# Causal mask of the running maximum added by TensorE, per-tile selectors, and values stored two token tiles at a time

## The diff under test

The mask is added in PSUM by a matmul with the identity, so one reduction a head takes the place of reduction, sum and second reduction; in a masked fill both reductions are released after the mask matmuls rather than after each fill. `dmx` becomes a plain copy of 16x128, and `selh` has one selector a query block, so 8 matmuls of 128 columns replace 2 of 512. V of two token tiles is laid side by side in one `vst`, stored once for every second tile in runs of 520 bytes instead of 260, with no second buffer: the first evacuation of the next pair of tiles waits for the store.

```diff
             self.gjobs += [(n, cc) for cc in range(4)]
         elif kind == "Q":
             self.now(("QS", n))
-        elif kind == "V" and u[3] == 2:
+        elif kind == "V" and u[3] == 2 and u[2] % 2:
             self.now(("VS", 4 * u[1] + u[2]))
         if kind in ("O", "F"):
             self.at(1, "A", n)
...
     dbf = place("dbf", [128, 2, 512], BF16)
     khat = place("khat", [128, NPAIR, 128], F32)
     qst = place("qst", [128, 512], BF16)
-    vst = place("vst", [128, 2, NPAIR, 2, 65], BF16)
+    vst = place("vst", [128, NPAIR, 2, 2, 65], BF16)
     st1 = sb_at
     for i in range(1, 4):
         xst.append(place(f"xst{i}", [128, D], F32, att0 + 8192 * (i - 1)))
...
                     n = UPOS[("V", gt // 4, gt % 4, 2)]
                     sp.wait_ge(evB[n % 2].sem, n // 2 + 1)
                     _inc(sp.dma_start(
-                        d_v[:, :, 130 * gt:130 * (gt + 1)].rearrange("r p e -> p r e"),
-                        vst[:, gt % 2].rearrange("p r h d -> p r (h d)")), sVS[gt % 2], 16)
+                        d_v[:, :, 130 * (gt - 1):130 * (gt + 1)].rearrange("r p e -> p r e"),
+                        vst[:].rearrange("p r b h d -> p r (b h d)")), sVS, 16)
                 elif kind == "WS":
                     u = e[1]
                     i = XUSES[u][1]
...
                 return t.matmul(m_ps[:, h, 0:width], qb[64 * h:64 * h + 64, a % NQ, 128 * s:128 * s + 128],
                                 kring[64 * h:64 * h + 64, x % NK, 0:width], start=True, stop=True)
+            def add_masks(f):
+
+                plain = sch.fills[f][3]
+                for h in (1, 0):
+                    _inc(t.matmul(m_ps[:, h, plain:plain + 256], ident[:], maskq[:], start=False, stop=True,
+                                  skip_group_check=True), tM)
+
             t.wait_ge(sIdent.sem, 16)
             t.wait_ge(vInit.sem, 1)
             t.wait_ge(pInit.sem, 2)
...
                     if a > 0:
                         t.wait_ge(aE.sem, 2 * sch.step0[a])
                     else:
-                        t.wait_ge(sMask.sem, 64)
+                        t.wait_ge(sMask.sem, 48)
                     for h in range(2):
-                        last = t.matmul(s_ps[:, h, :], selh[:, h, :], dmx[:].rearrange("r s q -> r (s q)"),
-                                        start=True, stop=True)
+                        for s in range(4):
+                            last = t.matmul(s_ps[:, h, 128 * s:128 * s + 128], selh[:, s, h, :], dmx[:],
+                                            start=True, stop=True)
                     _inc(last, tI)
                 elif kind == "MT":
                     a = e[1]
...
                         if f > 0:
                             t.wait_ge(vM.sem, 2 * f - 1)
                         fill_waits(f)
-                        _inc(fill(f, 1), tM)
+                        first = fill(f, 1)
+                        if not sch.fills[f][4]:
+                            _inc(first, tM)
                     if c > 0:
                         t.wait_ge(aE.sem, 2 * k)
                     _inc(score(k, 1), tS)
...
                             t.wait_ge(vM.sem, 2 * f)
                         if f == sch.fill0[sch.fills[f][0]]:
                             t.wait_ge(vD.sem, sch.fills[f][0])
-                        _inc(fill(f, 0), tM)
+                        second = fill(f, 0)
+                        if sch.fills[f][4]:
+                            add_masks(f)
+                        else:
+                            _inc(second, tM)
                 elif kind == "M":
                     f, alone = e[1:]
                     if not alone:
...
                     if f > 0 and f == sch.fill0[sch.fills[f][0]]:
                         t.wait_ge(vD.sem, sch.fills[f][0])
                     fill_waits(f)
-                    _inc(fill(f, 1), tM)
-                    _inc(fill(f, 0), tM)
+                    first = fill(f, 1)
+                    second = fill(f, 0)
+                    if sch.fills[f][4]:
+                        if f < sch.fill0[1]:
+                            t.wait_ge(sMask.sem, 48)
+                        add_masks(f)
+                    else:
+                        _inc(first, tM)
+                        _inc(second, tM)
                 elif kind == "PV":
                     k = e[1]
                     a, c = sch.steps[k]
...
                     if e[1] >= NV:
                         a_.wait_ge(tP.sem, sch.last_step(e[1] - NV) + 1)
                     if p >= 2 * (a // NPAIR):
-                        for s2 in range(2):
-                            a_.wait_ge(sVS[s2].sem, 16 * 2 * (p + 1))
+                        a_.wait_ge(sVS.sem, 16 * 2 * (p + 1))
                     _inc(a_.dma_start(vring[:, s, :], d_v[a % NPAIR][:, 520 * p:520 * (p + 1)]), sV[s], 16)
                 elif kind == "QL":
                     a = e[1]
...
                     elif u[0] == "V":
                         g, tt, kd = u[1:]
                         gt = 4 * g + tt
-                        if gt > 1 and kd == 0:
-                            a_.wait_ge(sVS[gt % 2].sem, 16 * (gt // 2))
+                        if gt > 1 and gt % 2 == 0 and kd == 0:
+                            a_.wait_ge(sVS.sem, 16 * (gt // 2))
                         elif gt == 0 and kd == 0:
                             a_.wait_ge(vInit.sem, 1)
                         if kd == 0:
-                            _inc(a_.activation(vst[:, gt % 2, 2:6, :, 0:64],
+                            _inc(a_.activation(vst[:, 2:6, gt % 2, :, 0:64],
                                                bank[:].rearrange("p (r h d) -> p r h d", h=2, d=64), AF.Copy), evB[n % 2])
                         elif kd == 1:
-                            _inc(a_.activation(vst[:, gt % 2, 6:10, :, 0:64],
+                            _inc(a_.activation(vst[:, 6:10, gt % 2, :, 0:64],
                                                bank[:].rearrange("p (r h d) -> p r h d", h=2, d=64), AF.Copy), evB[n % 2])
                         else:
-                            a_.activation(vst[:, gt % 2, 10:12, :, 0:64],
+                            a_.activation(vst[:, 10:12, gt % 2, :, 0:64],
                                           bank[:, 0:256].rearrange("p (r h d) -> p r h d", h=2, d=64), AF.Copy)
-                            _inc(a_.activation(vst[:, gt % 2, 0:2, :, 0:64],
+                            _inc(a_.activation(vst[:, 0:2, gt % 2, :, 0:64],
                                                bank[:, 256:512].rearrange("p (r h d) -> p r h d", h=2, d=64), AF.Copy),
                                  evB[n % 2])
                     elif u[0] in ("O", "F"):
...
                 elif kind == "M":
                     f = e[1]
                     a, s, p, plain, masked = sch.fills[f]
-                    if f == 0:
-                        v.wait_ge(sMask.sem, 64)
+                    width = plain + (256 if masked else 0)
                     for i, h in enumerate((1, 0)):
                         v.wait_ge(tM.sem, 2 * f + 1 + i)
-                        if plain:
-                            inst = v.tensor_reduce(mpart[:, 4 * h + s, p:p + 1], m_ps[:, h, 0:plain], AX.X, ALU.max)
-                        if masked:
-                            settle()
-                            inst = v.tensor_tensor(mm[:, h, :], m_ps[:, h, plain:plain + 256], maskq[:], ALU.add)
-                        _inc(inst, vM)
-                    if masked:
-                        v.wait_ge(vM.sem, 2 * f + 2)
-                        chain(v.tensor_reduce(mpart[:, s:8:4, 8:9], mm[:], AX.X, ALU.max))
+                        _inc(v.tensor_reduce(mpart[:, 4 * h + s, p:p + 1], m_ps[:, h, 0:width], AX.X, ALU.max), vM)
                 elif kind == "MF":
                     a = e[1]
                     v.wait_ge(vM.sem, 2 * sch.fill0[a + 1])
...
                     v.wait_ge(tT.sem, a + 1)
                     if a > 0:
                         v.wait_ge(tI.sem, a)
-                    _inc(v.tensor_tensor(dmx[:], m_ps[:, 0, :].bitcast(BF16)[0:16, 0:128].unsqueeze(1).to_broadcast([16, 4, 128]),
-                                         sel[:].unsqueeze(2).to_broadcast([16, 4, 128]), ALU.mult), vD)
+                    _inc(v.tensor_copy(dmx[:], m_ps[:, 0, :].bitcast(BF16)[0:16, 0:128]), vD)
                 elif kind == "D3":
                     a = e[1]
                     v.wait_ge(sD1.sem, 16 * (a + 1))
...
     return out
+def _select():
+
+    m = np.zeros((16, 4, 2, 128), np.float32)
+    for r in range(16):
+        m[r, r % 4, (r % 8) // 4, :] = 1.0
+    return m.reshape(16, 1024).astype(BFNP)
+
+
 _NC_CACHE = {}
```

More of the change, by code:

```diff
@@ L564, in build_nc @@
     mask_d = din("maskq", [128, 256], BF16)
-    sel_d = din("sel", [16, 4])
-    selh_d = din("selh", [16, 256], BF16)
+    selh_d = din("selh", [16, 1024], BF16)
     flag_d = din("oflag", [128, 1])
@@ L595, in build_nc @@
     maskq = place("maskq_sb", [128, 256], BF16)
```

(20 more changed lines are left out.)

## The computation

```python
def layer(x):                       # x: (4, 4096, 2048)
    h = layernorm(x)                # no scale, eps 1e-5
    Q, K, V = h @ W_Q, h @ W_K, h @ W_V        # 24 heads of 64
    # heads 0-3 and 4-11 also add a rank-8 term per head to K and V:
    #   K += (h[..., hi:] @ Fk) @ Pk,  V += (h[..., hi:] @ Fv) @ Pv
    s = where(causal, Q @ K.T / sqrt(64), -1e30)
    x = x + (softmax(s) @ V) @ W_O             # W_Q, W_K, W_V, W_O block triangular
    w = mean(abs(weight))
    wq = clip(round(weight / (w + 1e-5)), -1, 1)
    return x + (layernorm(x) * gamma + beta) @ wq.T + bias
```

## Where the time went without the edit

| | |
|---|---|
| median of 3 runs | 2782.87 us (2745.18 to 2840.64) |
| the profiled execution | 2746.28 us, span 2744.7 us on the slowest core |
| busy: PE, DVE, ACT, POOL | 2263.8, 1705.0, 1315.7, 668.9 us |
| chain that ended last | PE 49%, DMA 18%, DVE 12%, issue 9%, ACT 5%, POOL 5% |
| DMA packets | 280206, of them under 512 B 88240 |
| stretch 1120 to 1560 us | PE 371.63, DVE 328.73, ACT 229.65 us busy, DMA share 0.47 |
| DVE `dmx` (L1488) | 48 of 677 ns |
| PE waits for DVE: `m_ps` L1128 for `hl`, `s_ps` L1122 for `dmx` | 34.0 and 11.6 us |

### Profiler output for the unedited kernel

The page is one execution under the profiler, slowest core; times in us unless marked ns, Lnnn a source line. Parts: engine busy times, 40 slices in busy tenths (PEclk is TensorE's granted clock), DMA queues, the critical chain, the costliest instruction groups (busy, mean ns, idle before and its releaser), DMA issues.

```text
span 2744.7 us, 49993 instructions; the slowest of 8 cores (2697.2 to 2744.7 us)
## 1 busy us (share of the span) xinstructions
PE 2263.8 (82%) x11645; PEld 955.4 (35%) x11826; DVE 1705.0 (62%) x3170; ACT 1315.7 (48%) x2433; POOL 668.9 (24%) x1184
## 2 busy tenths in 40 slices
PE   2596887877798798789888888868898999999998
PEld 1254343333244233333332333312333333333343
DVE  4314575657675666777668887656676777777120
ACT  1021243424354455356554444535665667676743
POOL 3212242432322232122112211102212121212143
PEclk8898898998899899889998998868999999999999
DMA  9948375663653453244335764673424444443253
GB/s 213 168 63 146 107 171 106 127 145 88 136 122 80 107 102 87 78 116 87 82 76 160 176 157 123 119 246 89 107 91 112 107 116 109 115 110 97 78 152 93
DMA packets 280206, 326.85 MB, mean 119 GB/s; under 512 B 88240, under 2 KB 245120, under 8 KB 273920
## 3 DMA queue, kind: packets, MB, share of 16 engines
q1 hardware_dynamic: 156032, 187.40, 27.7%
q10 hardware_dynamic: 110592, 101.20, 15.6%
q0 software_dynamic: 13312, 35.03, 7.7%
HBM read 265.71 MB, written 75.89 MB: 124 GB/s over the span
## 4 chain that ended last, share of the span: by engine, by line
PE 49%; DMA 18%; DVE 12%; issue 9%; ACT 5%; POOL 5%; SPq 1%; ACTq 1%; DVEq 1%; POOLq 0%; another core or an unknown queue 0%
PE o_ps L1182 11%; PE s_ps L1089 9%; PE pb L1080 6%; PE m_ps L1104 6%; PE pb L1035 4%; DMA rb<-d_rd 4%; DVE mpart L1464 4%; PE pb L999 4%; PE pb L1058 3%; DMA d_rd<-drc 2%; PE pb L1016 2%; DMA d_dk<-dbf 2%; POOL dbf L899 2%; DMA xst<-x_seq 2%; POOL khat L902 2%
## 5 line engine op out<-in xcount | busy, mean ns | idle before, releaser
L1464 DVE TENSOR_REDUCE mpart<-m_ps 128x1 f32<-128x512 f32 (+1 forms) x1536 | 945.5, 652 | 388.8 <-PE m_ps L1104 382.6
L1104 PE MATMUL m_ps<-kring,qb 64*128 64x512 bf16 (+1 forms) x1728 | 561.6, 390 | 196.5 <-DVE mpart L1464 129.7
L1089 PE MATMUL s_ps<-qb,dring 64*128 64x512 bf16 (+3 forms) x1920 | 590.1, 367 | 34.4 <-ACT pt L1311 16.1
L1311 ACT ACTIVATE pt<-s_ps 128x512 bf16<-128x512 f32 (+1 forms) x672 | 396.4, 590 | 437.7 <-PE s_ps L1089 416.2
L1182 PE MATMUL o_ps<-pt,vring 128*65 128x512 bf16 (+3 forms) x1920 | 563.5, 377 | 45.8 <-POOL pt L915 23.1
L1313 ACT ACTIVATE pt<-s_ps 128x512 bf16<-128x512 f32 (+1 forms) x672 | 395.9, 589 | 87.7 <-PE s_ps L1089 85.1
L999 PE MATMUL pb<-xhat,wk_sb 128*128 128x512 bf16 x1005 | 278.6, 399 | 43.9 <-ACT kst L1252 18.5
L1089 PEld LDWEIGHTS s_ps<-qb,dring 64*128 64x128 bf16 x1920 | 138.7, 94 | 417.5 <-issue 396.7
L946 POOL TENSOR_TENSOR x<-part,x 128x512 f32<-128x512 f32 x128 | 162.9, 1274 | 491.1 <-ACT part L1281 481.2
L1035 PE MATMUL pb<-wv_sb,xhat 128*128 128x512 bf16 (+1 forms) x1299 | 274.3, 342 | 4.9 <-issue 1.2
L1080 PE MATMUL pb<-wf_sb,xnt 128*128 128x512 bf16 x978 | 256.8, 386 | 10.3 <-ACT xnt L1288 6.4
(11 more groups left out here) (95 smaller groups left out, 2005.0 us busy)
## 6 DMA issues: line engine op xcount, KB each, us to landing
xst<-x_seq SPq DMA_DIRECT2D x64, 512.0 KB, 7.0
xst<-wft SPq DMA_DIRECT2D x64, 512.0 KB, 5.5
vring<-d_v ACTq DMA_DIRECT2D x240, 130.0 KB, 2.7
kring<-d_k ACTq DMA_DIRECT2D x240, 128.0 KB, 2.9
dring<-d_dk ACTq DMA_DIRECT2D x240, 128.0 KB, 3.0
x<-x_seq SPq DMA_DIRECT2D x16, 1024.0 KB, 6.2
x<-fbias POOLq DMA_DIRECT2D x16, 1024.0 KB, 8.7
out_own<-x SPq DMA_DIRECT2D x15, 1024.0 KB, 4.6
```

Source lines behind the costliest of these rows:

```text
L1089: return t.matmul(s_ps[:, h, q0:512], dring[64 * h:64 * h + 64, x % ND, 128 * (c % 4):128 * (c % 4) + 128], qb[64 * h:64 * h + 64, a % NQ, ...
L1104: return t.matmul(m_ps[:, h, 0:width], qb[64 * h:64 * h + 64, a % NQ, 128 * s:128 * s + 128], kring[64 * h:64 * h + 64, x % NK, 0:width], ...
L1311: _inc(a_.activation(pt[:, k % NP, 0, q0:512], s_ps[:, 0, q0:512], AF.Exp), aE)
L1464: inst = v.tensor_reduce(mpart[:, 4 * h + s, p:p + 1], m_ps[:, h, 0:plain], AX.X, ALU.max)
```

## Measured

New time over old: 0.9837, so faster.

| | before | after |
|---|---|---|
| median of the runs | 2764.02 us (4 runs, 2739.27 to 2840.64) | 2693.74 us (4 runs, 2687.47 to 2708.44) |
| profiled execution, slowest core | span 2744.7 us | span 2685.8 us |
| profiled execution, mean of the eight cores' spans | 2721.4 us | 2665.8 us |
| profiled execution, mean of the eight cores' granted clocks | 0.919 | 0.935 |

The ratio is 0.9837 (95% interval 0.9807 to 0.9867): faster by 1.6%, clear of the noise and inside 2%.

What follows compares the result with a forecast made beforehand. TensorE was taken to set the pace, with VectorE close behind and holding it up at the fills of the maximum. The terms -95 + 55 - 10 + 10 = -40 us took 2783 to about 2743 us, range 2680 to 2810.

Steps and rivals of the forecast that it cites:

- the sum of -40 us: Whole kernel: -95 for VectorE, +55 for TensorE, -10 for transfers, +10 for the missing second buffer, from 2783 to about 2743 us.
- 10 us won: Stores of values, 16 instead of 32: eases the transfers the chain waits for in the middle, perhaps 10 us.
- 10 us lost for the missing buffer: First two groups, where tiles follow each other faster than a store lands (9.7 us): about 10 us in all.
- half of the short packets gone: Stores of values: 12 x 128 runs each, but 16 stores instead of 32, so half of 49,152 short packets go.
- VectorE's relief: Masked fills and job tails: half of TensorE's 171.5 us waits and some for hl and dmx, 95 us saved.
- the 160 us of work: VectorE at the masked fills: 96 x (0.99 + 0.68), or 160 us removed, most of it slack elsewhere.
- half of TensorE's waits at the fills: Fills of the maximum, where VectorE holds up TensorE for 171.5 us: half counted as saved, within the 95 us.
- TensorE's added work: Mask matmuls, counted at 50 us, plus some 5 us for the selectors: 55 us added.
- The price of one matmul: Mask matmul of 256 columns on TensorE: 149.2/1056 = 0.14 us each, 384 of them 54 us.
- 50 us of 54 for the masks: 384 mask matmuls on TensorE take 54 us, 50 counted; using all 128 rows, they can't run beside a score.
- The 5 us for the selectors: Selector matmuls on TensorE: some 5 us added.
- The other side: VectorE's relief is slack; TensorE's added 55 us and ScalarE's single-buffer stalls show: 2850 us; slower by over 2%, chance 0.11.

## Afterwards

### Why the prediction was right in its direction and wrong in its terms

**The main cause.** The kernel became 1.6% faster (ratio 0.9837) by two gains of like size, in both of which TensorE waits less for VectorE: 246.5 us of such waits before, 193.2 after (mean of eight cores). First, the mask on TensorE: by itself it gave 0.9893. It takes 139 us of busy time off VectorE, worth 49 us, and puts 384 matmuls on TensorE, which with the later start of the reductions cost 20 us: with those matmuls added and VectorE's work left as it was, the kernel took 1.0074 of its time before. This gain lies mostly at the end of a job, where TensorE waits for the maxima, `hl`: 31.8 us before, 15.6 with the mask alone. Second, the stores of values in 520-byte runs: by themselves they gave 0.9875 with VectorE's work untouched. This gain lies at the fills, where TensorE waits for VectorE to free `m_ps`: 158.9 us before, 134.2 with the stores alone, the wait for `hl` unchanged.

**The range and direction.** Forecast were 2743 us, 40 less than the 2783 us known then, a range of 2680 to 2810, and 0.62 for staying within 2%. Measured were 2693.74 us. 40 us of 2783 is 1.4%, and the ratio came out at 1.6%; the rest of the distance is that the median of the first three runs of before lay high (most later ones took 2735 to 2753 us). That the sum of -40 us came out nearly right was luck: its terms were wrong in opposite ways.

**The step that failed most: the stores of values were booked at zero**, 10 us won against 10 us lost for the missing buffer. With the stores alone changed the kernel took 0.9875 of its time, 34 us less; on top of the rest of the change they gave 12 us by the slowest core and 18 us by the mean of the cores' spans. The gain was sized as a general easing of transfers, with half of the short packets gone. In fact all 49,152 packets under 512 bytes went and 24,576 of 520 bytes took their place, and the gain had a path of its own. A store of 1,536 short packets stood just ahead of the load of `rb`, the row sums that VectorE multiplies by, in the same queue; in one place of the trace before (core 0, 1334 to 1345 us) `rb` came some 4 us late, and VectorE (4.35 us) and TensorE (4.57 us) stood. VectorE's wait for `rb` fell from 83.6 to 61.7 us with the stores alone, 18.4 of these 21.9 us beside a store. That this wait is worth time was shown without any part of the change: with the multiplication by `rb` four ticks of the schedule later the kernel before took 0.985 of its time (0.976 to 0.9941). The loss shows as a wait, ScalarE's for the store, which rose from 1.9 to 23.9 us; that it cost time is not shown. The stretch before the attention took 297.0 us before and 297.3 us with the whole change; with the stores alone it took 304.7 us, but 301.5 to 301.7 us in four kernels whose stores were untouched.

**VectorE's relief was put at 95 us and measured at 49.** The steps that got shorter were seen rightly, though the 160 us of work that were counted for the mask came to 139 us of busy time. The step that failed was to take half of TensorE's waits at the fills as the work's fault: with the mask alone, 146.4 us of 158.9 were left there. It was the wait at the end of the job that halved. A good part of the waits at the fills was VectorE standing in order behind a transfer: the kernel before with the later multiplication lost 35 us of them with all of VectorE's work in place.

**TensorE's added work was put at 55 us and measured at 20 us** (24 us by the mean of the cores' spans). The price of one matmul, 0.14 us, was about right: in the trace after, the next matmul starts 0.23 us after the first of a pair of them. What was too high was the share that shows, 50 us of 54 for the masks: with the masks alone added it was 20 to 24 us. The 5 us for the selectors can't be told from nothing: with mask, selectors and short copy, but not the stores, the kernel took 0.9879 of its time, against 0.9893 with the mask alone.

**The other side**, 2850 us if VectorE's relief were slack, didn't come. But the danger seen in the single buffer is real: with the whole change and the same data stored as two transfers in runs of 260 bytes, one right behind the other, the kernel took 1.0255 of the time of the kernel before, 4.2% more than with runs of 520. The packets of 260 bytes took 37.8 ns each in the trace before and those of 520 bytes 48.8 ns after (means of eight cores), so the same bytes cost 0.65 of the DMA engines' time.

The page "DMA: Bandwidth & Descriptors" of the Trainium skill, section Specifications, gives 512 bytes as the least transfer for the full rate; these packets, 29% longer in time for twice the bytes, agree in direction.

### What to carry to other kernels

Before pricing a busy engine's relief, ask what that engine stands behind in its own order: here a late 256 KB load held VectorE, VectorE held TensorE, and moving the multiplication behind it by four ticks of the schedule was worth about as much as the whole change (0.985, known only to within 0.976 to 0.994, and 0.984). A store made of many short runs is to be judged by what is issued just behind it on its queue, not by its share of the DMA time alone; where the second buffer is given up, make the runs long, for with short ones the single buffer cost 4.2%. Price a matmul by how much later the next one starts, not by busy time over count, which for short groups has the fill and drain in it (0.12 against 0.20 us here). Measure two gains each alone and together, since they need not add up.

### What the runs showed of the hardware that had not been expected

- The granted clock rose with the change. Its mean over cores and runs was 0.918 before, 0.928 with the mask alone, 0.920 with the stores alone and 0.932 with both. By the profiled executions, TensorE stood at the lower of its two levels (1.2 and 2.4 GHz) for 437 us before and for 346 us after. Shorter gaps go with it: with nothing changed but the multiplication by `rb` four ticks later, and as much work on every engine, it was 0.923 to 0.924 in three runs, against 0.917 to 0.920 in the five of the kernel before beside them. How much of the 1.6% the clock gave was not separated. In one place of the trace before (core 0), with TensorE idle behind a late load from 1340.4 to 1344.9 us, the clock was 1.00 up to 1344, 0.78 in the next microsecond, 0.50 in the two after it and 1.00 from 1348, with TensorE busy again. "TensorE: Matmul & The Clock Gate" of the Trainium skill, Part 1 (What's actually happening), says that the throttled state is the default and activity releases it; the trace agrees in this place.
- Added matmuls alone moved the clock from 0.918 to 0.923 and the time up by 0.7%: denser work did not pay for itself.
- Two transfers of 1,536 packets of 260 bytes issued back to back, with one buffer, took the issuing queue 0.65 us each in the median and 11.2 us at most, 13 of 256 over 3 us; the stores of 1,536 packets of 520 bytes in the whole change took 0.37 us in the median and 1.5 us at most (all cores). The short packets took 62.9 ns each, against 37.8 ns where one such store went out at a time.
